# A fused attention and expert kernel: the attention loop's stages regrouped so that a tile's query and key projection runs two steps ahead

**Profiler page.** The page is one execution under the profiler, slowest core; times in us unless marked ns, Lnnn a source line. Parts: engine busy times, 40 slices in busy tenths (PEclk is TensorE's granted clock), DMA queues, the critical chain, the costliest instruction groups (busy, mean ns, idle before and its releaser), DMA issues.

```text
span 659.9 us, 15388 instructions
## 1 busy us (share of the span) xinstructions
PE 518.1 (79%) x3971; PEld 364.2 (55%) x3972; DVE 469.4 (71%) x1609; ACT 296.0 (45%) x843; POOL 379.7 (58%) x558
## 2 busy tenths in 40 slices
PE   4485969899889889889879989871259999999900
PEld 3142535455456446446546546441159999999900
DVE  7748758787977976976987977824526666666638
ACT  1142436465555555464456454412126565655600
POOL 1212336565686586586587585566715666666645
PEclk9596979999998998997998998965559999999965
DMA  9000160000010010000000010000222222222166
GB/s 302 15 9 8 40 265 15 12 9 18 14 33 22 9 33 27 10 30 22 17 30 27 13 34 25 13 27 10 70 58 68 61 65 68 68 59 68 55 186 197
DMA packets 40732, 34.81 MB, mean 53 GB/s; under 512 B 6381, under 2 KB 37584, under 8 KB 40288
## 3 DMA queue, kind: packets, MB, share of 16 engines
q1 hardware_dynamic: 31696, 23.10, 12.3%
q0 software_dynamic: 4320, 8.47, 3.7%
q10 hardware_dynamic: 4656, 2.53, 1.3%
HBM read 18.72 MB, written 11.61 MB: 46 GB/s over the span
## 4 chain that ended last, share of the span: by engine, by line
POOL 30%; issue 26%; DVE 23%; PE 15%; DMA 3%; ACT 1%; SPq 1%; POOLq 1%; DVEq 0%; ACTq 0%
POOL expert_out L713 10%; POOL expert_in L649 6%; PE S L1221 3%; POOL nrs L610 3%; DVE Pm L873 3%; PE O L1237 2%; DVE nst L950 2%; PE O L1240 2%; POOL seen_p L712 2%; DMA kp<-k 2%; DVE qw L867 2%; POOL gg L666 2%; POOL np L625 1%; POOL y_all L638 1%; POOL k L598 1%
## 5 line engine op out<-in xcount | busy, mean ns | idle before, releaser
L564 ACT ACTIVATE Pm<-S,smallt 128x128 f32<-128x128 f32 x284 | 81.0, 368 | 77.1 <-PE S L1366 77.1
L713 POOL DMA_INDIRECT expert_out<-kp,state x71 | 72.9, 1026 | 36.2 <-issue 36.2
L873 DVE TENSOR_TENSOR Pm<-S,cst 128x512 f32<-128x512 f32 x128 | 82.2, 683 | 13.0 <-PE S L1221 11.0
L1221 PE MATMUL S<-qeo,kT 32*128 32x256 f32 x512 | 78.5, 424 | 0.0
L1366 PE MATMUL S<-zT_all 128*128 128x128 f32 x568 | 77.3, 280 | 0.0
L1366 PEld LDWEIGHTS S<-zT_all 128*128 128x128 f32 x568 | 70.7, 196 | 0.5
L610 POOL TENSOR_TENSOR nrs<-nve,half 128x4 f32<-128x4 f32 (+3 forms) x35 | 31.9, 910 | 61.5 <-DVE nve L957 61.2
L649 POOL DMA_INDIRECT expert_in<-work,desti x56 | 56.0, 1001 | 14.6 <-issue 13.6
L1105 DVE COPY zT_all<-w1T 128x512 f32 x71 | 30.4, 428 | 41.0 <-PE S L1366 26.3
L1240 PE MATMUL O<-Pm,vs 128*17 128x128 f32 x1024 | 57.4, 299 | 0.0
L1221 PEld LDWEIGHTS S<-qeo,kT 32*128 32x128 f32 x512 | 48.1, 196 | 14.9 <-issue 7.4
(11 more groups left out here) (224 smaller groups left out, 1216.7 us busy)
## 6 DMA issues: line engine op xcount, KB each, us to landing
state<-expert_in SPq DMA_DIRECT2D x71, 65.0 KB
kp<-k SPq DMA_DIRECT2D x32, 112.0 KB, 2.1
x_all<-in_x_dram SPq DMA_DIRECT2D x8, 256.0 KB, 6.5
w1T<-in_W1T_dram SPq DMA_DIRECT2D x1, 2048.0 KB, 8.8
w2T<-in_W2T_dram SPq DMA_DIRECT2D x1, 2048.0 KB, 14.1
y_all<-expert_out SPq DMA_DIRECT2D x8, 256.0 KB, 4.9
w1T<-expert_out SPq DMA_DIRECT2D x8, 256.0 KB, 5.4
out_dram<-x_all ACTq DMA_DIRECT2D x8, 256.0 KB, 2.6
```

Of the source, the lines that this page charges most:

```text
L564: act.activation(hT[:, u % 2, k, :], S[u % 2][:, k * P:(k + 1) * P], ACT.Gelu, bias=smallt[:, bass.ds(e * 4 + k + SM_B1, 1)]).then_inc(s[" ...
L713: pool.indirect_dma_start(Y, bass.IndirectOffsetOnAxis(ap=xt[:, u, D + 1:D + 2].bitcast(I32), axis=0), ys[:, u, :], None, bounds_check=2 * ...
L873: dve.tensor_tensor(Pm[:, 4 * j:4 * j + 4, :], S[j % 2][:, :].rearrange("p (h i) -> p h i", i=P), mask, ALU.mult).then_inc(s["pm"], 1)
L1221: ins = pe.matmul(S[j % 2][:, half_ * 256:(half_ + 1) * 256], kT[r:r + 32, half_, :], qeo[r:r + 32, b % 2, half_, :, :], start=True, stop= ...
```

**Starting point.**

| | before |
|---|---|
| median of 3 runs | 656.46 us |
| profiled execution, own time | 661.79 us |
| its span in the trace | 659.9 us |
| mean granted TensorE clock | 0.878 |
| busy TensorE (matmul) | 518.1 us (79%) |
| busy VectorE | 469.4 us (71%) |
| busy GpSimd | 379.7 us (58%) |
| busy ScalarE | 296.0 us (45%) |

**Task.**

```python
h = _layernorm(x) * (1 + ca) + sa
x = x + ga * attn(h)                       # below
h = _layernorm(x) * (1 + cb) + sb
x = x + gb * ffn(h)                        # top-2 of 8 experts, hidden 512, exact gelu

# attn(h)
v, p = split(_ln(h) @ W_in);  q = _ln(h) @ Wq + bq;  k = _ln(h) @ Wk + bk
q, k = softmax(q over the head's 16), softmax(k over the head's 16)
k = (1 - smear) * k + smear * k_of_the_token_before
q, k = q / s, k / s
attn = tril(q @ k^T * mask)                # mask: exp(-slope * distance), 8 heads; 1, 8 heads
o = (attn / (attn.sum(-1) + 1e-5)) @ v
out = _ln((silu(p) * o) @ W_out)
```

**Change tried.** The lists of all four computing engines in the loop are regrouped. In step n, queries and keys are projected for tile n+2 instead of n+1, and the maximum, the subtraction and the exponential follow for n+2 in the same step. The transposes of the keys go from the head of step n to its later part and are of tile n+1; they use the free half of bank TD instead of TA. The keys-values product of tile n goes from the end of step n to its middle, behind two of the four value groups. Its masking into own_kv stays in step n, and the update of the state with it is done in step n+1. The transposes for the output of tile n-1 (bank M) come behind the first two score groups, and the copy of O is at the head of the next step. VectorE's back part of tile n-1 comes behind the first two masks. GpSimd does norm_power of the step before at the head of its step, then the scaling of the keys for n+1, and the sends are spread over other steps. The last chunk's keys-values products, and their masking and update, which nothing reads, are left out.

```diff
+        def carried(n):
+            return min(n, NT - B)
...
-            def front(n, b):
+            def exponential(n):
                 until(act, s["d"], n + 1)
                 until(act, s["tq"], n)
                 until(act, s["k2"], n)
                 until(act, s["sum"], n)
                 act.activation(ex[:, :], qk[:, :], ACT.Exp).then_inc(s["e"], 1)
+            def values(n, b):
                 until(act, s["pvp"], n + 1)
-                until(act, s["u"], n - 1)
+                until(act, s["u"], carried(n - 1))
+                until(act, s["o"], n - 1)
                 act.copy(vs[:, b % 2, :, 0:DH], heads(PV[:, 0:DE])).then_inc(s["vv"], 1)
                 until(act, s["sp"], n - 3)
...
+            def keys(n):
+                until(act, s["tk"], n + 1)
+                until(act, s["sc"], 4 * n)
+                act.copy(kT[:, :, :], TD[:, 2 * P:].rearrange("p (i t) -> p i t", i=2)).then_inc(s["kt"], 1)
...
-            def step(c, b, first=False, last=False):
+            def step(c, b):
                 n = c * 4 + b
                 nxt = (b + 1) % B
-                until(act, s["tk"], n + 1)
-                until(act, s["o"], n)
-                act.copy(kT[:, :, :], TA[:, 0:2 * P]).then_inc(s["kt"], 1)
-                if not isinstance(n, int) or n > 0:
+                if n > 0:
+                    outputs_T(n - 1)
                     normalise(n - 1)
-                if not last:
-                    front(n + 1, nxt)
-                if not last:
+                if n + 1 < NT:
                     queries(n + 1, nxt)
-                if not first:
+                if n > 0:
                     until(act, s["tg"], n)
                     until(act, s["y"], n - 1)
                     act.copy(gT[:, :, :], TA[:, 0:2 * P]).then_inc(s["gt"], 1)
                     if z_there(n):
-                        act.activation(zT_all[:, bass.ds((n + 6) * P, P)], TA[:, 384:512], ACT.Identity,
+                        act.activation(zT_all[:, (n + 6) * P:(n + 7) * P], TA[:, 384:512], ACT.Identity,
                                        bias=1.0).then_inc(s["n_za"], 1)
+                if n + 1 < NT:
+                    values(n + 1, nxt)
+                    keys(n + 1)
                 if b == 0 and routed(c):
                     take_h(c - BEHIND)
+                if n > 0:
+                    until(act, s["y"], n)
+                    act.copy(y_all[:, (n - 1) % 4, :], TA[:, 256:256 + D]).then_inc(s["yc"], 1)
+                if n + 2 < NT:
+                    exponential(n + 2)
                 if b == 1 and routed(c):
                     rows_of(c - BEHIND)
-                if not first:
-                    until(act, s["y"], n)
-                    act.copy(y_all[:, (n - 1) % 4, :], TA[:, 256:256 + D]).then_inc(s["yc"], 1)
-                if b == 1 and routed(c):
                     weigh(c - BEHIND)
-                until(act, s["o"], n + 1)
-                until(act, s["g"], n)
-                act.copy(oT[:, :, :], O[:, :]).then_inc(s["oc"], 1)
...
-            SENDS = {(3, 0): (0,), (3, 1): (1, 2, 3), (0, 0): (4,), (0, 1): (5, 6, 7)}
+            SENDS = {(3, 1): (0, 1, 2), (0, 1): (3, 4, 5), (1, 0): (6, 7)}
             def sends(c, b, place):
-                turn = c - 1 if b == 0 else c
+                turn = c - 1 if b < 2 else c
                 if routed(turn):
...
-            def step(c, b, first=False, last=False):
+            def step(c, b):
                 n = c * 4 + b
-                until(pool, s["kf"], n + 1)
-                until(pool, s["u"], n)
-                pool.tensor_tensor(heads(kw[:, :]), heads(kf[:, b % 2, 0:P]), bcast(cst[:, C_WK:C_WK + HD], DH),
-                                   ALU.mult).then_inc(s["kw"], 1)
+                if n > 0:
+                    norm_power(n - 1)
+                if n + 1 < NT:
+                    keys(n + 1)
+                if c < NC - 1:
+                    until(pool, s["kf"], n + 1)
+                    until(pool, s["u"], n)
+                    pool.tensor_tensor(heads(kw[:, :]), heads(kf[:, b % 2, 0:P]), bcast(cst[:, C_WK:C_WK + HD], DH),
+                                       ALU.mult).then_inc(s["kw"], 1)
                 sends(c, b, 0)
-                if not first:
+                if n > 0:
                     gate(n - 1, (b - 1) % B)
+                if n + 1 < NT:
+                    silu(n + 1, (b + 1) % B)
+                if n > 0:
                     affine_products(n - 1, (b - 1) % B)
-                if not last:
-                    front(n + 1, (b + 1) % B)
-                if not first:
                     affine_sums(n - 1, (b - 1) % B)
                 sends(c, b, 1)
-                norm_power(n)
-                sends(c, b, 2)
...
-                until(dve, s["u"], n - 1)
+                until(dve, s["u"], carried(n - 1))
+                until(dve, s["tk"], n - 1)
...
-            def step(c, b, first=False, last=False):
-                n = c * 4 + b
-                nxt = (b + 1) % B
-                if b == 2 and routed(c):
-                    take_places(c - BEHIND)
-                if not last:
-                    front1(n + 1, nxt)
-                if not first:
-                    back(n - 1, (b - 1) % B)
-                masked(n, 0)
-                masked(n, 1)
-                if not last:
-                    front2(n + 1, nxt)
-                masked(n, 2)
-                masked(n, 3)
-                if not last:
-                    queries(n + 1, nxt)
-                if b == 1 and routed(c):
-                    choose(c - BEHIND)
-                if b == 2 and routed(c):
-                    settle(c - BEHIND)
-                if not last:
-                    front3(n + 1, nxt)
-                statistics(n)
-
-                until(dve, s["u"], n + 1)
-                dve.tensor_tensor(own_kv[:, :, :], M[:, 0:2 * HV].rearrange("p (h w) -> p h w", w=VW),
-                                  cst[:, C_BM:C_BM + 2 * HV].rearrange("p (h w) -> p h w", w=VW),
-                                  ALU.mult).then_inc(s["s1"], 1)
+            def carry(n, b):
                 until(dve, s["s1"], n + 1)
                 until(dve, s["o"], n + 1)
                 for half_ in range(2):
                     own = state[:, b, 8 * half_:8 * half_ + 8, 0:VW]
                     dve.scalar_tensor_tensor(own, own, cst[:, C_LAM + half_:C_LAM + half_ + 1],
                                              own_kv[:, 8 * half_:8 * half_ + 8, :], ALU.mult, ALU.add).then_inc(s["st"], 1)
+            def products(n):
+                until(dve, s["u"], n + 1)
+                until(dve, s["st"], 2 * n)
+                dve.tensor_tensor(own_kv[:, :, :], M[:, 0:2 * HV].rearrange("p (h w) -> p h w", w=VW),
+                                  cst[:, C_BM:C_BM + 2 * HV].rearrange("p (h w) -> p h w", w=VW),
+                                  ALU.mult).then_inc(s["s1"], 1)
+            def step(c, b):
+                n = c * 4 + b
+                nxt = (b + 1) % B
+                if n + 1 < NT:
+                    front2(n + 1, nxt)
+                masked(n, 0)
+                masked(n, 1)
+                if n > 0:
+                    back(n - 1, (b - 1) % B)
+                if n + 1 < NT:
+                    query_sums(n + 1, nxt)
+                masked(n, 2)
+                masked(n, 3)
+                if 0 < n <= NT - B:
+                    carry(n - 1, (b - 1) % B)
+                if n + 1 < NT:
+                    queries(n + 1, nxt)
+                    front3(n + 1, nxt)
+                if c < NC - 1:
+                    products(n)
+                if n + 2 < NT:
+                    front1(n + 2, (b + 2) % B)
+                statistics(n)
                 if b == 0 and routed(c):
                     take_logits(c - BEHIND)
+                if b == 1 and routed(c):
+                    choose(c - BEHIND)
+                if b == 2 and routed(c):
+                    take_places(c - BEHIND)
+                    settle(c - BEHIND)
...
-                until(pe, s["s1"], n + 1)
+                until(pe, s["s1"], carried(n + 1))
...
-                until(pe, s["kt"], n + 2)
...
-            def step(c, b, first=False, last=False):
-                n = c * 4 + b
-                nxt = (b + 1) % B
+            def keys(n, b):
                 until(pe, s["kf"], n + 1)
-                until(pe, s["yc"], n - 1)
+                until(pe, s["qT"], n + 1)
+                until(pe, s["kt"], n)
                 for i in range(2):
-                    ins = pe.transpose(TA[:, i * P:(i + 1) * P], kf[:, b % 2, i * P:(i + 1) * P], ident)
+                    ins = pe.transpose(TD[:, (2 + i) * P:(3 + i) * P], kf[:, b % 2, i * P:(i + 1) * P], ident)
                 ins.then_inc(s["tk"], 1)
-                if b == 2 and routed(c):
-                    until(pe, s["vp"], 2 * n + 2)
-                    places(c - BEHIND)
-                if not last:
```

(150 more changed lines are left out.)

**Predicted.** No single engine bounds the 32-step loop; the limit moves. Gains of 0.3 + 0.3 + 1.0 + 1.6 = 3.2 us a turn, about 26 us over eight turns: 656.5 - 26 = 630 us, range 610 to 654 us.

**Effect.** The edit cost 7.3% of the run time.

The change made the kernel slower: median 703.75 us (701.14 to 706.1, 4 runs) against 656.89 us (4 runs), ratio 1.0726 with a 95% interval of 1.064 to 1.0812. The forecast was 630 us.

The account below looks back on a forecast made before the run.

Parts of the forecast that it names:

- It takes out short chains: In the 32-step loop: almost no work removed, but TensorE and VectorE no longer wait for product, keys or exponential.
- the crowded steps can borrow from the idle ones: In each four-step turn: engines may be about a step apart, so steps even out; about 26 us over eight turns.
- The product comes in mid-step, so VectorE need not stand still for it.: At the step's end: VectorE's waits for the keys-values product, 23.4 us in six waits, would go.
- The two VectorE-bound steps can lose only 0.56 and 0.47 us; the other two I put at about 12.0 and 11.3 us: In a four-step turn of 50.4 us: first two steps gain 0.3 us each, last two 1.0 and 1.6 us.
- The other side: TensorE's projection behind the output projection inherits 2 us of ScalarE's wait in 28 steps: 56 us, about 686 us; chance 0.09.

**Why the prediction was wrong.**

**What happened.** The changed kernel took 703.75 us against 656.89 us, where 630 us was forecast. The reordered loop is slower because its lists, which every engine works through in order, hold two closed rings of waits; the stretches shown took 13.27 and 14.65 us for one step. Moving ScalarE's copies of values and gate input for tile n+1 ahead of the copy of the gated output of tile n-1, and nothing else, took the changed kernel from 703.75 to 674.56 us; moving besides TensorE's projection for tile n+2 from behind the output projection to ahead of the third score group took it to 659.43 us, a ratio of 1.0038 (1.001 to 1.0067) to the kernel before. So cutting the first ring gave back 29.2 us, cutting the second another 15.1 us, and about 3 us are left. These runs come from three sessions, in which the kernel before took 656.89, 655.98 and 656.61 us. Everything else of the change (the deeper projection, the product in mid-step, the state update a step later) is in that 659.43 us kernel and brings no gain in its time.

**"It takes out short chains", and then "the crowded steps can borrow from the idle ones".** This is the step that failed. The forecast was that the change only cuts chains of waits, and that steps then even out. I counted the chains that the change cut and not the ones it closed. The cuts themselves came true: from 100 to 440 us TensorE's weight loads had waited 34.7 us and its matmuls 15.0 us for the exponential, and 9.3 and 6.5 us for the keys, and the changed kernel has none of these waits. But new chains closed. The gate of tile n-1 on GpSimd frees TensorE's transposes, those free ScalarE's copy, and the change had put the input of silu for tile n+1 behind that copy and silu ahead of GpSimd's affine parts, softmax scaling and next gate. The gate then lets the next transposes start, and the ring is closed. From one gate to the next the chain ran 13.27 us, in a step without sends, where the kernel before took 12.4 and 12.1 us for such steps. Being allowed to run a step ahead on paper brought nothing on this ring: each engine was held by what followed from its own former output. GpSimd waited 78.6 us for the last of ScalarE's pieces that feed silu (ep) in the 340 us from 100 to 440 us, and not once in the kernel before; with the copies moved ahead it waited 20.5 us. The same placement alone, put into the kernel before, cost 9.2 us (665.81 against 656.61 us). It costs less there; that GpSimd scales the keys before it comes to silu in that kernel is the likely reason, which was not tested.

**"The product comes in mid-step, so VectorE need not stand still for it."** VectorE's wait for the product rose from 23.4 us to 37.2 us, and it waited 36.4 us more for the late projection. A point in the middle of TensorE's list is not earlier in time if the list itself is held. The wait for the projection belongs to the second ring: VectorE's maximum stands ahead of the masks of the next step, and the projection that feeds it stood behind the scores that need those masks. With the projection moved up, on top of the first ring's cut, no wait for it was left.

**"The two VectorE-bound steps can lose only 0.56 and 0.47 us; the other two I put at about 12.0 and 11.3 us."** The sum took each engine's busy time as the floor of a step and assumed that the steps would come near it: 3.2 us off a turn of 50.4 us. It also had VectorE idle in both of the last two steps, where it was busy 10.95 of 13.00 us in the third. A measured turn is 58.2 us, in steps of 14.5, 15.8, 14.6 and 13.3 us, of which VectorE is busy 9.97, 10.91, 8.33 and 10.10 us. These steps were set by the rings and not by the busy time of the engine that the forecast took as full; the forecast had no term for that. Nor does the borrowing that was to bring 26 us show with both rings undone: in that kernel's profile the third to sixth turns take 205.1 us against 201.5 us before. Shorter are only the second turn (42.9 against 46.1 us), which has little routing beside it, and the last seven steps (71.3 against 81.9 us), part of whose work the change leaves out; the start and the end take 4 us more, and the timed runs show no gain.

**The other side.** The forecast's way to a slower kernel was that TensorE inherits ScalarE's wait ahead of the gate copy, 686 us. The place was near (that copy is an edge of the first ring) but the path was another: from 100 to 440 us TensorE did not once wait for that copy ahead of its output projection, though ScalarE's wait ahead of it grew from 47.0 to 58.5 us. What stood behind the copy and cost time were the copies of the values and of silu's input, as moving these alone shows. The number, 686 us, came nearer than 630 us by another path, which is luck. Giving slower by over 2% a chance of only 0.09 was a second error.

**Other explanations that fell.** That the two sends ahead of a gate cause the loss: with them moved behind the gate the kernel took 711.05 us. With the first ring cut as well it took 667.78 us, 6.8 us less than with that cut alone, at intervals that just overlap: a smaller cost of their own isn't excluded. That VectorE merely had its waits in a bad place and 1.9 us of statistics could fill them: with the statistics ahead it took 774.94 us, because they need GpSimd's updated x_all, which VectorE then waited for 96.1 us.

**The lists are strictly in order.** GpSimd stood idle 3.02 us ahead of silu at 298.94 us although the input of the affine products behind it was ready: ScalarE had finished it at 293.27 us. The Trainium skill, "Perfetto Trace Analysis", section "Tensor Engine Instruction (MATMUL, LD_WEIGHTS)", says that ScalarE, VectorE and GpSimd are strict FIFOs; the trace agrees with it.

**The clock is part of the price, and a consequence.** Where TensorE stood for a late engine, the granted clock fell behind it:

```profile
276.00:280.00 4.00, 1.30 (x13) 0.57 (x11) 2.48 (x7) 2.81 (x7) 3.44 (x7) 1.00 0.16 50
280.00:288.00 8.00, 6.45 (x31) 4.54 (x35) 1.92 (x4) 2.13 (x8) 4.60 (x6) 0.57 0.03 9
304.00:308.00 4.00, 2.33 (x10) 1.48 (x11) 3.82 (x19) 2.70 (x7) 2.72 (x5) 1.00 0.00 0
308.00:314.00 6.00, 6.00 (x36) 4.07 (x34) 3.27 (x9) 1.91 (x7) 1.57 (x3) 0.52 0.08 25
```

These are windows of the changed kernel: in the first TensorE's matmuls are busy 1.30 of 4 us at full clock, because it stood 4.25 us for the gate (until 281.55 us), and the 8 us from 280 run at 0.57, mostly at the lower level of 1.2 GHz. The same follows 2.33 busy of 4 us, in which it stood 1.46 us for VectorE's masks (until 307.01 us). From 100 to 440 us the mean is 0.93 before, 0.86 after, 0.90 with the first ring cut and 0.92 with both. The Trainium skill, "TensorE: Matmul & The Clock Gate", section "What's actually happening", says that a gate sets half or full rate by how busy the array has recently been; the trace agrees. How many microseconds of the two rings are waits and how many are slow clock behind them was not separated.

**What stays open.** The first cut moves the copies of the values together with silu's input, so how the 29.2 us divide between the two isn't known. The second cut was not tried without the first: its 15.1 us hold with the first already made. Nor is it known how much of either ring is due to the 1.40 us of routing pieces on VectorE, which the change put behind the statistics, or what the place of the sends is worth once the first ring is cut. The last 3 us were not followed up.

**What to carry to other kernels.**

When in-order engines are pipelined deeper, write the lists down and follow each new placement round until it comes back to the same instruction of the next step: a regrouping can close a ring of a step's length that no busy share shows. A wait line that is wholly new in the profile (here GpSimd for ScalarE's ep, 78.6 us, and VectorE for the projection, 36.4 us) names a suspect edge, and moving that one call tests it. Put what depends only on early data (the projection, the copies of it) ahead of what comes back from the previous tile in every list, and don't fill an engine's idle time with work that itself waits on the late engine (here the statistics, 774.94 us).

**What the runs showed of the hardware.**

TensorE can lose in clock what others lose in waits: one turn's matmuls, nearly the same ones, were busy 48.89 us at a granted clock of 0.85 and 44.66 us at 0.93. A TensorE that is "busy" 13.99 of 14.50 us, as in the first step of the changed turn, need not have more to do than elsewhere: it ran at a granted 0.77 there, and in the next step as many matmuls (91) took 11.49 us at 1.00. Just before that step it had stood 1.46 us for VectorE's masks, until 248.89 us.
